# Second layer's scores: fifteen products on VectorE, six of them folded, a running maximum, three product buffers

## The edit

VectorE makes the products of all distances but 0; GpSimd makes that of distance 0 alone. For six rows (4 to 9) VectorE then adds the upper four of the eight products to the lower four in place, and TensorE adds 4 instead of 8. No row is added up by VectorE alone any longer. The products go round three buffers. The maximum is kept in a buffer `m` of its own: it is first filled with the bias of the outer row and, for each row, with the bias over the positions ahead of its distance; then each finished row is taken into it, three rows behind the products. The copy and the fifteen small operations that fill it stand in VectorE's program between the last slot sums and the clipping. The slot maxima move behind the fifth product on VectorE, and on TensorE their transposes move behind eight sums.

```diff
+FOLDED = (4, 5, 6, 7, 8, 9)
+RING = 3
...
-                m = xs[:, :, :].rearrange("p k d -> p (k d)")
+                m = r("m", [P, SEQ])[:, :]
...
+                ring = (prod[:, 0, :, :], prod[:, 1, :, :], xn[:, :, :].rearrange("p t d -> p (t d)").rearrange("p (h n) -> p h n", h=HD))
...
                         pool.wait_ge(qkv_back, 16 * 3 * BATCH)
-                        for n, s in enumerate(QK_POOL):
...
+                        nc.gpsimd.tensor_tensor(ring[0], q[:, :, :], kk[:, :, :], ALU.mult).then_inc(pool_prod, 1)
+                        pool.wait_ge(var2_ready, 1)
+                        nc.gpsimd.tensor_tensor(rstd2[:, :], var2[:, :], half[:, 0:1].to_broadcast([P, NPT]), ALU.pow).then_inc(rstd2_ready, 1)
+
+                        pool.wait_ge(qk_sum, NO)
...
-                        take_sums(len(QK_SUMS) - 4)
-                        for n, s in enumerate(QK_OWN):
...
+                        take_sums(4)
+                        for n in range(2):
+                            act.wait_ge(bT_tr, n + 1)
+                            nc.scalar.activation(bT[:, 8 * n:8 * n + 8, :].rearrange("p t q -> p (t q)"),
+                                                 acc_p[:, n, :].bitcast(BF16), ACT.Copy).then_inc(bT_out, 1)
+                        take_sums(NO - 8)
...
                         all_halves(dve, step)
 
+                        link(nc.vector.tensor_copy(m[:, :], mb[:, NO:NO + 1].to_broadcast([P, SEQ])))
+                        for s in range(1, NO):
+                            link(nc.vector.tensor_scalar(m[:, 0:OFFS[s]], m[:, 0:OFFS[s]], mb[:, s:s + 1], None, ALU.max))
+
                         dve.wait_ge(xd, 2 * NT + 4)
                         for n in range(4):
                             nc.vector.tensor_scalar(Z[:, 0, n * BANK:(n + 1) * BANK], acc_p[:, n, :], -33000.0, 65000.0, ALU.max, ALU.min).then_inc(clipped, 1)
 
+                        def score_product(s):
+
+                            off, w = OFFS[s], SEQ - OFFS[s]
+                            buf = ring[s % RING]
+                            if s >= RING:
+                                dve.wait_ge(qk_sum, s - RING + 1)
+                            if s in FOLDED:
+                                link(nc.vector.tensor_tensor(buf[:, :, 0:w], q[:, :, off:SEQ], kk[:, :, 0:w], ALU.mult))
+                                nc.vector.tensor_tensor(buf[:, 0:HD // 2, 0:w], buf[:, 0:HD // 2, 0:w], buf[:, HD // 2:HD, 0:w], ALU.add).then_inc(dve_prod, 1)
+                            else:
+                                nc.vector.tensor_tensor(buf[:, :, 0:w], q[:, :, off:SEQ], kk[:, :, 0:w], ALU.mult).then_inc(dve_prod, 1)
+
+                        def score_max(s):
+
+                            dve.wait_ge(sum_out, s + 1)
+                            if s > 0:
+                                dve.wait_ge(m_ready, s)
+                            nc.vector.tensor_tensor(m[:, OFFS[s]:], m[:, OFFS[s]:], sc[:, s, OFFS[s]:], ALU.max).then_inc(m_ready, 1)
...
-                        score_product(0)
                         score_product(1)
+                        score_product(2)
                         dve.wait_ge(sq2, 1)
                         nc.vector.tensor_scalar(var2[:, :], var2[:, :], 1.0 / D, EPS, ALU.mult, ALU.add).then_inc(var2_ready, 1)
                         dve.wait_ge(sc_in, 1)
-                        for k in range(2, len(DVE_ORDER)):
-                            score_product(k)
+                        for s in range(3, NO):
+                            score_product(s)
+                            score_max(s - 3)
+                            slot_maxima() if s == 5 else None
...
-                        nc.vector.tensor_reduce(m, sc[:, :, :].rearrange("p s n -> p n s"), AX.X, ALU.max).then_inc(m_ready, 1)
-                        dve.wait_ge(m_ready, 1)
+                        for s in range(NO - 3, NO):
+                            score_max(s)
+                        dve.wait_ge(m_ready, NO)
...
+                        def score_sums(start, stop):
+
+                            for s in range(start, stop):
+                                w = SEQ - OFFS[s]
+                                pe.wait_ge(pool_prod, 1) if s == 0 else pe.wait_ge(dve_prod, s)
+                                if s >= 2:
+                                    pe.wait_ge(sum_out, s - 1)
+                                parts = HD // 2 if s in FOLDED else HD
+                                for d in range(parts):
+                                    last = nc.tensor.matmul(acc_p[:, 2 + s % 2, 0:w], ident[:, :], ring[s % RING][:, d, 0:w], start=d == 0, stop=d == parts - 1)
+                                last.then_inc(qk_sum, 1)
+
+                        score_sums(0, 4)
...
+                        score_sums(4, 8)
                         pe.wait_ge(br_ready, 1)
...
-                        score_sums(6, len(QK_SUMS))
+                        score_sums(8, NO)
                         pe.wait_ge(y_ready, 4)
```

More of the change, by code:

```diff
@@ L949, in layer1_block @@
                 centre = r("centre", [P, D])
-                prods = {"pool": (prod[:, 0, :, :], g_ffn[:, :, :].rearrange("p t d -> p (t d)").rearrange("p (h n) -> p h n", h=HD)),
-                         "dve": (prod[:, 1, :, :], xn[:, :, :].rearrange("p t d -> p (t d)").rearrange("p (h n) -> p h n", h=HD))}
+                ring = (prod[:, 0, :, :], prod[:, 1, :, :], xn[:, :, :].rearrange("p t d -> p (t d)").rearrange("p (h n) -> p h n", h=HD))
                 XT0 = Z[:, 0, :].rearrange("p (j d) -> p j d", j=NPT)
@@ L978, in layer1_block @@
                 (clipped, slot_tr, sq2, var2_ready, rstd2_ready, tanhed, slot_tr2, xt_out, y_prod, y_ready,
-                 br_ready, bT_tr, bT_out, pool_prod, dve_prod, own_red, qk_sum, sum_out, sc_in, sc_sub, sc_exp, sc_ready, m_ready, fin_last, sg_done) = map(sem, (
+                 br_ready, bT_tr, bT_out, pool_prod, dve_prod, qk_sum, sum_out, sc_in, sc_sub, sc_exp, sc_ready, m_ready, fin_last, sg_done) = map(sem, (
                     "clipped", "slot_tr", "sq2", "var2_ready", "rstd2_ready", "tanhed", "slot_tr2", "xt_out", "y_prod", "y_ready",
-                    "br_ready", "bT_tr", "bT_out", "pool_prod", "dve_prod", "own_red", "qk_sum", "sum_out", "sc_in", "sc_sub", "sc_exp", "sc_ready", "m_ready", "fin_last", "sg_done"))
+                    "br_ready", "bT_tr", "bT_out", "pool_prod", "dve_prod", "qk_sum", "sum_out", "sc_in", "sc_sub", "sc_exp", "sc_ready", "m_ready", "fin_last", "sg_done"))
                 (lgb_ready, exb, sum_ready, fours_ready, twos_ready, sum2_ready, den_ready, inv_ready, ct, yb_ready, yb_out, pv_prod, pv_add, pv_low,
@@ L1099, in _ @@
                         half_sums(0, 0)
-                        pool.wait_ge(m_ready, 1)
+                        pool.wait_ge(m_ready, NO)
                         nc.gpsimd.tensor_tensor(sc[:, 0:NS // 2, :], sc[:, 0:NS // 2, :], over_s(m, NS // 2), ALU.subtract).then_inc(sc_sub, 1)
@@ L1158, in _ @@
                         nc.scalar.activation(sc[:, :, :], over_n(mb), ACT.Copy).then_inc(sc_in, 1)
[L1159 to L1162, removed]
                         def take_sums(count):
                             for _ in range(count):
-                                i = taken[0]
-                                s = QK_SUMS[i]
+                                s = i = taken[0]
                                 off, w = OFFS[s], SEQ - OFFS[s]
@@ L1190, in _ @@
                             nc.scalar.activation(Z[:, 0, n * BANK:(n + 1) * BANK], lg[:, n, :], ACT.Copy).then_inc(xt_out, 1)
-                        take_sums(len(QK_SUMS) - 4)
-                        for n, s in enumerate(QK_OWN):
-                            off = OFFS[s]
-                            act.wait_ge(own_red, n + 1)
-                            nc.scalar.activation(sc[:, s, off:SEQ], sc[:, s, off:SEQ], ACT.Identity, bias=mb[:, s:s + 1]).then_inc(sc_in, 1)
+                        take_sums(4)
[4 more added lines that the diff above has]
+                        take_sums(NO - 8)
                         act.wait_ge(y_prod, 4)
@@ L1262, in _ @@
                             nc.vector.tensor_scalar(Z[:, 0, n * BANK:(n + 1) * BANK], acc_p[:, n, :], -33000.0, 65000.0, ALU.max, ALU.min).then_inc(clipped, 1)
-                        bn, bres = bm[:, :, 0, :], bm[:, :, 1, :]
-                        link(nc.vector.tensor_tensor(bn, bn, bres, ALU.max))
-                        link(nc.vector.tensor_scalar(brow[:, :, 0:SLOTS], bn, -1.0, None, ALU.mult))
-                        link(nc.vector.scalar_tensor_tensor(bres, bn, -1.0, brow[:, :, 0:SLOTS], ALU.mult, ALU.subtract))
@@ L1268, in _ @@
[L1268 to L1286, removed]
@@ new lines, in score_max, with slot_maxima @@
+                        def score_max(s):
[3 more added lines that the diff above has]
+                            nc.vector.tensor_tensor(m[:, OFFS[s]:], m[:, OFFS[s]:], sc[:, s, OFFS[s]:], ALU.max).then_inc(m_ready, 1)
```

(28 more changed lines are left out.)

## The computation

```python
for off in OFFSETS:                       # (1 << j) * tau, j < 11, tau < 4
    if off == 0:      ks_ = k
    elif off >= N:    ks_ = jnp.zeros_like(k)      # N = 256: score is the bias alone
    else:             ks_ = _shift(k, off)
    scores.append(jnp.einsum('bhnd,bhnd->bhn', q, ks_) * scale)
scores = jnp.stack(scores, axis=-1) + pos_bias.T[None, :, None, :]
attn = jax.nn.softmax(scores, axis=-1)
```

## Where the time went without the edit

| quantity | value |
|---|---|
| time, median of 3 runs | 543.93 us (543.21 to 545.13) |
| the profiled execution's own time | 543.71 us |
| its span in the profile | 541.6 us |
| TensorE matmuls busy | 443.8 us (82% of the span) |
| VectorE busy | 419.5 us (77%) |
| GpSimd busy | 373.4 us (69%) |
| ScalarE busy | 237.6 us (44%) |
| mean granted TensorE clock | 0.943 |
| granted clock at 350 to 360, 360 to 370, 370 to 380 us | 1.00, 0.83, 1.00 |

### Profiler output for the unedited kernel

The page is one execution under the profiler, slowest core; times in us unless marked ns, Lnnn a source line. Parts: engine busy times, 40 slices in busy tenths (PEclk is TensorE's granted clock), DMA queues, the critical chain, the costliest instruction groups (busy, mean ns, idle before and its releaser), DMA issues.

```text
span 541.6 us, 8229 instructions
## 1 busy us (share of the span) xinstructions
PE 443.8 (82%) x2714; PEld 353.8 (65%) x2722; DVE 419.5 (77%) x664; ACT 237.6 (44%) x510; POOL 373.4 (69%) x239
## 2 busy tenths in 40 slices
PE   3958989897545779999999779979767999988492
PEld 3938988776434434554555358979657999888492
DVE  6484775734885389999999867986998877989964
ACT  1155665457632446665666537204622222332140
POOL 5317665527750188999999959812978999999117
PEclk9998999998876989999999999989987999989887
DMA  8722333211110599940000000000000000000302
GB/s 215 240 82 65 90 84 67 53 41 49 53 41 0 223 139 144 285 62 0 0 0 0 1 0 2 6 6 0 1 0 1 2 1 0 0 0 1 137 19 78
DMA packets 29191, 29.65 MB, mean 55 GB/s; under 512 B 3828, under 2 KB 24820, under 8 KB 28519
## 3 DMA queue, kind: packets, MB, share of 16 engines
q1 hardware_dynamic: 26886, 24.58, 18.9%
q0 software_dynamic: 2272, 4.66, 3.6%
HBM read 20.37 MB, written 8.86 MB: 54 GB/s over the span
## 4 chain that ended last, share of the span: by engine, by line
POOL 38%; DVE 10%; PE 8%; issue 6%; ACT 3%; POOLq 0%; DVEq 0%
POOL l_Z L1051 10%; POOL prod L1090 9%; POOL l_Z L1047 8%; POOL l_q L1097 5%; PE l_acc L1432 5%; DVE prod L1279 2%; DVE l_xs L1303 1%; DVE sc L1285 1%; POOL l_ew L1080 1%; POOL sc L1102 1%; DVE l_ew L1321 1%; DVE xn L1279 1%; PE l_acc L1395 1%; PE l_acc L1485 1%; ACT sc L1213 1%
## 5 line engine op out<-in xcount | busy, mean ns | idle before, releaser
L1395 PE MATMUL l_acc<-l_Z,l_xs 128*128 128x512 f32 x128 | 64.7, 628 | 7.1 <-POOL l_Z L1051 6.9
L1047 POOL TENSOR_TENSOR l_Z<-l_Z,l_am 128x1024 f32<-128x1024 f32 x32 | 61.3, 1915 | 6.3 <-DVE g_ffn L1244 5.7
L325 POOL DMA_INDIRECT l_xg<-l_x_d,l_source x39 | 38.0, 974 | 39.2 <-DVE l_source L739 18.8
L1090 POOL TENSOR_TENSOR prod<-sc,l_v 128x2048 f32<-128x2048 f32 (+15 forms) x16 | 60.1, 3754 | 5.1 <-ACT sc L1216 3.2
L1051 POOL TENSOR_TENSOR l_Z<-l_Z,l_sr 128x1024 f32<-128x1024 f32 x32 | 61.4, 1919 | 1.5 <-DVE l_sr L1250 1.5
L1463 PE MATMUL l_lg<-xhl,ph 128*128 128x256 f32 (+1 forms) x128 | 48.7, 380 | 0.0
L464 PE MATMUL l_lg<-l_xT,l_wj 128*128 128x128 f32 x312 | 43.6, 284 | 4.9 <-DVE l_fu L769 3.2
L1383 PE MATMUL l_lg<-ph,l_xth 128*128 128x512 f32 x64 | 43.5, 679 | 1.8 <-DVE g_ffn L1244 1.7
L1143 ACT ACTIVATE l_Z<-l_Z 128x1024 f32<-128x1024 f32 x32 | 33.9, 1060 | 24.9 <-POOL l_Z L1047 24.9
L464 PEld LDWEIGHTS l_lg<-l_xT,l_wj 128*128 128x128 f32 x312 | 38.6, 195 | 9.4 <-DVE l_wj L775 6.1
L1136 ACT ACTIVATE l_Z<-l_lg 128x1024 f32<-128x1024 f32 x32 | 32.7, 1023 | 24.9 <-PE l_lg L1386 24.9
(11 more groups left out here) (310 smaller groups left out, 1211.6 us busy)
## 6 DMA issues: line engine op xcount, KB each, us to landing
l_y_d<-l_yo SPq DMA_DIRECT2D x39, 64.0 KB
a_qkv_d<-sc SPq DMA_DIRECT2D x2, 1024.0 KB, 4.8
x_res<-in_x SPq DMA_DIRECT2D x4, 256.0 KB, 3.6
sc<-in_gating SPq DMA_DIRECT2D x1, 1024.0 KB, 7.9
sc<-in_up SPq DMA_DIRECT2D x1, 1024.0 KB, 10.2
l_x_d<-xn SPq DMA_DIRECT2D x4, 256.0 KB, 6.2
prod<-in_phiT SPq DMA_DIRECT2D x1, 1024.0 KB, 4.7
a_qkv_d<-prod SPq DMA_DIRECT2D x1, 1024.0 KB, 8.7
```

The source lines that it names most:

```text
L1047: nc.gpsimd.tensor_tensor(zhalf(v), zhalf(v), over_slots(am, v), ALU.subtract).then_inc(zs, 1)
L1090: nc.gpsimd.tensor_tensor(prod[:, k, :, off:], sc[:, t:t + 1, off:].broadcast_to([P, HD, SEQ - off]), vv[:, :, 0:SEQ - off], ALU.mult).the ...
L1395: last = nc.tensor.matmul(acc_p[:, n, :], xs[:, k, :], Z[:, k, n * BANK:(n + 1) * BANK], start=False, stop=True, skip_group_check=True)
```

## On the chip

The edit cost 1.1% of the run time.

The changed kernel takes 549.91 us (median of 4 runs, 548.55 to 551.23) against 544.5 us (median of 4 runs): a ratio of 1.011, with a 95% interval of 1.0084 to 1.0136. It is slower, by about 1.1%.

The account below looks back on a forecast made before the run. TensorE's last score sum sets the logits' start and the end; the filling delays clipping by 4.5 us. 371.7 + 4.5 - 370.93 = 5.3, less 0.5, is 4.8, taken as 4.1 us: 548.0 us, between 543.0 and 551.0.

Parts of the forecast that it names:

- The rule behind it: VectorE's small operations wait for GpSimd's running instruction; here a scaling of 1.91 us, then a product of 4.52 us.
- the other small operations need about 2 us: On VectorE, fourteen filling operations wait for GpSimd's product to end near 319.4, then need about 2 us.
- the delay passes through unchanged: Clipping starts near 321.4 instead of 316.94 us, and everything behind it moves by 4.5 us.
- the forecast had 0.8: Without the filling's delay, the chunks' logits would start at 371.7 us against 370.93 before: no gain.
- the 5.3 us of the forecast: Later start of the chunks' logits: 371.7 + 4.5 - 370.93 = 5.3 us.
- TensorE's work hardly changes: On TensorE, six folds save about 10.3 us; four rows that VectorE added itself cost about 9 more.
- The forecast of 46 us for sums, transposes and expert matmuls: TensorE's work after the centring matmuls was put at about 46 us, apart from waiting.
- TensorE would wait 3.7 us: TensorE waits some 3.7 us where the slot maxima delay the sixth and seventh products.
- the forecast's strongest counter case: Small operations don't wait, TensorE runs without gaps: logits at 368, time about 540.5 us; faster overall was given 0.12.
- the shorter maximum buys about 0.5 us at the tail: The 8 us maximum leaving VectorE's tail gains about 0.5 us, as the scores' exponentials idle ScalarE only 0.54 us.
- the end moves with the start of the chunks' logits: The kernel's end shifts with the chunks' logits, whose start TensorE's last score sum sets, at 370.93 us before.
- the sum's own 4.8 us: Total slowdown of 5.3 less 0.5 us; lowered to 4.1 us because some waits should shrink.

## Looking back

### Why the prediction was right, and where its sizes were off

The kernel became slower by 1.1%, 549.91 against 544.5 us, and the forecast was 548.0 us, slower. The main cause is the one it gave. The fifteen small operations that fill the maximum stand on VectorE ahead of the clipping of the slot inputs, and one of them waits for the scaling that GpSimd is running (1.60 us) and the next for GpSimd's product (4.43 us). The clipping starts 9.87 us after GpSimd's last slot scaling instead of 3.99, and TensorE's centring matmuls wait for it. Added alone to the kernel before, the filling raises the time by 6.25 us (550.22 against 543.97 us; 0.8 to 1.6%), 4.22 us of which are seen at the start of the chunks' logits. Taken out of the changed kernel alone it gives back 3.35 us (546.56 us), with the chunks' logits 5.38 us earlier.

The rule behind it was read from one row of the kernel before, a 16-element operation of VectorE that took 1.21 us and ended with GpSimd's product; the same operation takes 0.17 us now that no product runs beside it. The Trainium skill, "SBUF — State Buffer", section "Who interferes with whom", says that VectorE and GpSimd share a port pair as an exclusive lock, held for the whole instruction, that a `tensor_scalar` can take it in a two-port mode, and that a `tensor_tensor` with both inputs in SBUF contends for it too. The traces agree: 1.60 and 4.43 us of waiting, and with GpSimd's product held back until behind the filling, the filling took 5.53 instead of 9.73 us while VectorE's first product took 4.32 instead of 2.27 us.

Holding that product back did not shorten the kernel, though (549.79 us). The clipping came 4.08 us earlier, but the sum of the eighth row of scores ran slowly there (3.62 instead of 1.95 us), and 1.70 us were left at the logits. So how much of the filling's delay reaches the logits differs with where TensorE's clock falls behind it, and no run shows what decides that.

Point by point:

- That the other small operations need about 2 us was too low: the twelve that wait for nothing took 3.4 us (318.86 to 322.30), 0.24 to 0.33 us each. This is 1.4 us of the miss.
- That the delay passes through unchanged left out the clock. TensorE idled 6.75 us, the granted clock in the ten microseconds around its return was 0.69, so part of them ran at 1.2 GHz instead of 2.4, and the centring took 5.27 instead of 3.81 us. With seven matmuls in the gap, whose result is overwritten, it took 3.84 us and the logits started 1.56 us earlier; the time of that kernel (550.45 us) did not fall with them, so what the clock is worth at the end is not shown.
- These two make 2.9 us, and the new order of the scores without the filling delayed the logits by 1.40 us where the forecast had 0.8. Yet the logits came 6.78 us later, only 1.5 us more than the 5.3 us of the forecast. Without the filling, the eighth row's sum and the transposes behind it ran slowly (3.62 and 1.33 us), with it they did not (1.95 and 1.06 us), so 1.9 us of the delay were given back. The forecast had nothing of this: that it came so near is in part luck.
- That TensorE's work hardly changes was summed wrongly: six folds were to save 10.3 us and the four rows that VectorE had added itself to cost about 9. Two of those four are folded, and the 9 us have them at half already, so the folds of the other rows save 6.9 us (from 3.56 us for a row of 252 positions) and the work grows by about 2 us. The sums took 40.4 us with the filling out and the slot maxima late; before they took 39.7 us, 1.7 us of it because one sum ran at a lower clock (4.76 us, where it took 3.08 with the filling added). The forecast of 46 us for sums, transposes and expert matmuls stands apart from those two terms and was near (47.1 us in that run).
- That TensorE would wait 3.7 us where the slot maxima delay VectorE's sixth and seventh products was of the right order: 2.46 and 0.71 us without the filling, 2.74 us in all with it. It was booked as fixed, though, and it decides the sign of the rest. With the filling out and the slot maxima moved behind the thirteenth product, the kernel takes 540.43 us, a ratio of 0.9936 (0.9905 to 0.9966) to the kernel before. This is the forecast's strongest counter case, 540.5 us if nothing waits for GpSimd and TensorE runs without gaps: right in size, but it needed both pieces out of the way.
- That the shorter maximum buys about 0.5 us at the tail held: the exponentials of the scores now follow those of the chunks at once, 0.65 us nearer to the first logits.
- That the end moves with the start of the chunks' logits holds only to within 2 us: from the first logit to the end of the span the profiled executions took 170.2 to 172.3 us.
- Taking 4.1 us instead of the sum's own 4.8 us, because some waits should shrink, had no row behind it. The medians differ by 5.4 us.

So the start of the chunks' logits, counted from the last slot scaling, adds up as 57.98 us before, less 3.23 us for the new order of the scores by itself, plus 4.63 us for the slot maxima in its middle, plus 5.38 us for the filling: 64.76 us after. The sizes hold for the pieces taken out in this order; in the kernel before, the filling moves the logits by 4.22 us. The new order by itself gains because TensorE waits less between the centring and the logits, 1.41 instead of 4.60 us.

### What to carry to other kernels

A small operation costs what it waits for: before putting one into an engine's idle gap, look at what the engine that it can wait for runs in that gap (here GpSimd's product, 4.43 us of waiting), and count each dependent operation (here 0.24 to 0.33 us) as well. When work moves to an engine whose results a second engine takes one by one, what else stands in the first engine's order between two results can be paid in full (here 3.43 us for the slot maxima); move it to where that engine is ahead. A change can hold a gain and lose it by two small pieces, so undo the pieces one at a time before judging the whole. Here one of them was moved and the other left out; a kernel that fills the maximum at another place was not run.

### What the runs showed of the hardware that was not expected

The first small operation, on a tile of one element per partition, did not wait: it took 0.23 us at 312.54 us, beside a GpSimd scaling that ran from 312.43 to 314.34 us. The next two, of 2 and 3 elements, waited. Whether the size is the reason was not tried.

The clock does not follow the length of one gap alone. Without the filling, TensorE waited 2.46 us for the seventh row and the sums of that row and the next took 2.94 and 3.62 us, at a clock of 0.75; with seven matmuls put into the gap ahead of the centring it waited 2.47 us at the same place and they took 1.94 and 1.91 us, at a clock of 1.00. What differs ahead of the two gaps was not found.
